# Issue order of one DMA queue in a strip-wise attention and feed-forward kernel: input and residual loads, stores and stack copies rearranged

### Which function is being tuned?

```python
x = x + conv_ref(_ln_c(x), ...)       # x: (2, 96, 256, 256)
#   qs: 64 queries of each window; ks, vs: unfold_windows, 144 keys
#   attn = softmax(qs @ ks^T + rel_pos_emb(qs)); out = proj(attn @ vs)
t = _to_tokens(x)
t = t + _L0_ffn_ref(_ln_t(t), ...)    # 96 -> 384 -> 96, relu
x = _from_tokens(t, x)
```

### What does the change do?

The exp that each load waits for is altered: input pieces 0 to 2 go behind exps 1, 2 and 3 of the 16 (before: 1, 3 and 5); all four residual pieces and then input pieces 3 to 6 go behind exp 16 (before: piece c behind exp 2c+1, residual pieces with pieces 3 to 6). The first store comes behind the K and Q copies of heads 3 to 5 and ahead of their position-logit copies; the other three follow those. The placing of the left-over values moves from ahead of the stores to between the two copies of the maxima.

```diff
-            def stack_parts(a):
-                for half in range(2):
+            def stack_parts(a, half, kinds):
...
-            def store(i):
-                for f in range(NQ):
-                    sp.wait_ge(f_out, nth(i, NQ, f + 1))
-                    sp.dma_start(y_strips[i, :, f * N:(f + 1) * N], y_sb[:, f % 2, :]).then_inc(f_stored[f % 2], 16)
+            def store(i, f):
+                sp.wait_ge(f_out, nth(i, NQ, f + 1))
+                sp.dma_start(y_strips[i, :, f * N:(f + 1) * N], y_sb[:, f % 2, :]).then_inc(f_stored[f % 2], 16)
...
             def load_x_during_attn(i):
                 sp.wait_ge(ln_xc, nth(i + 2, NL, 0))
-                for c in range(NK):
-                    sp.wait_ge(exp_done, nth(i, 2 * QUADS, 2 * c + 1))
+                for c in range(3):
+                    sp.wait_ge(exp_done, nth(i, 2 * QUADS, c + 1))
                     load_x_chunk(i + 2, c)
-                    if c >= NK - NQ:
-                        load_residual(i, c - NK + NQ)
+                sp.wait_ge(exp_done, nth(i, 2 * QUADS, 2 * QUADS))
+                for f in range(NQ):
+                    load_residual(i, f)
+                for c in range(3, NK):
+                    load_x_chunk(i + 2, c)
...
             with sp.Fori(0, STRIPS - 1) as i:
                 load_x_during_attn(i)
-                stack_parts(i + 1)
+                stack_parts(i + 1, 0, slice(0, 4))
+                stack_parts(i + 1, 1, slice(0, 2))
+                store(i, 0)
+                stack_parts(i + 1, 1, slice(2, 4))
+                for f in range(1, NQ):
+                    store(i, f)
+                load_valid(i + 2)
+                stack_max(i + 1, 0)
                 place_left(i + 1)
-                store(i)
-                load_valid(i + 2)
-                stack_max(i + 1)
+                stack_max(i + 1, 1)
```

More of the change, by code:

```diff
@@ L288, in stack_parts @@
                             (lh_stacked, NK + 2 * NQ, OWS, ((lh_hi, q_stack, R_LH), (lh_lo, q_stack, R_LH + OWS))),
-                            (lw_stacked, NP, DH, ((lw_hi, q_stack, R_LW), (lw_lo, q_stack, R_LW + DH)))):
+                            (lw_stacked, NP, DH, ((lw_hi, q_stack, R_LW), (lw_lo, q_stack, R_LW + DH))))[kinds]:
                         if half == 0:
@@ L333, in load_valid, with stack_max @@
                 sp.dma_start(x_hi[C:C + 1, :], x_valid[b, :, :]).then_inc(valid_loaded, 16)
[L335 to L341, removed]
+            def stack_max(a, g):
+                sp.wait_ge(nm_done, nth(a, 2, g + 1))
+                first = MP[0] * 128 // QN
+                groups = (slice(0, first), slice(first, QG))[g]
+                sp.dma_start(q_stack[R_MAX:R_MAX + 1, groups, :, :].rearrange("o g h (j t) -> o (g h j) t", t=128),
+                             nm[g][:, :]).then_inc(nm_stacked[g], 16)
             sp.wait_ge(ln_xc, NL)
@@ L345, in _ @@
                 load_x_chunk(1, c)
-            stack_parts(0)
+            stack_parts(0, 0, slice(0, 4))
+            stack_parts(0, 1, slice(0, 4))
             place_left(0)
             load_valid(1)
-            stack_max(0)
+            stack_max(0, 0)
+            stack_max(0, 1)
             with sp.Fori(0, STRIPS - 1) as i:
                 load_x_during_attn(i)
-                stack_parts(i + 1)
+                stack_parts(i + 1, 0, slice(0, 4))
[6 more added lines that the diff above has]
+                stack_max(i + 1, 0)
                 place_left(i + 1)
-                store(i)
-                load_valid(i + 2)
-                stack_max(i + 1)
+                stack_max(i + 1, 1)
             for f in range(NQ):
                 load_residual(STRIPS - 1, f)
-            store(STRIPS - 1)
+            for f in range(NQ):
+                store(STRIPS - 1, f)
             sp.wait_ge(valid_loaded, 16 * STRIPS)
```

### What did one profiled run look like?

How to read it: one execution, slowest core, us unless ns; L and a number is a source line. 1 busy time by engine, 2 the same in 40 slices (tenths; PEclk the granted TensorE clock), 3 DMA queues, 4 the chain that set the end, 5 groups by cost and what they waited for, 6 DMA issues and landing times.

```text
span 6528.9 us, 236191 instructions
## 1 busy us (share of the span) xinstructions
PE 5539.4 (85%) x94480; PEld 3729.1 (57%) x94480; DVE 5125.0 (78%) x8688; ACT 3706.5 (57%) x5618; POOL 2115.7 (32%) x1804
## 2 busy tenths in 40 slices
PE   5888888888888888888888888888888888888887
PEld 2655656556556555565555655655655555555555
DVE  4787777877877778778777788787787878877877
ACT  3555555555555555555555555555555555555555
POOL 0232333423423323234232342342332332332333
PEclk8999899999999999999999999999999999999999
DMA  3434344344343443444434434434344344344342
GB/s 70 79 77 80 70 78 82 74 82 79 78 82 73 78 81 76 78 77 80 82 66 79 82 75 83 80 77 83 74 83 79 77 81 80 78 80 80 77 80 56
DMA packets 380144, 506.69 MB, mean 78 GB/s; under 512 B 96936, under 2 KB 273657, under 8 KB 379298
## 3 DMA queue, kind: packets, MB, share of 16 engines
q1 hardware_dynamic: 379298, 492.96, 40.2%
HBM read 133.62 MB, written 50.33 MB: 28 GB/s over the span
## 4 chain that ended last, share of the span: by engine, by line
PE 64%; issue 14%; DVE 13%; ACT 6%; SPq 1%; DVEq 1%; DMA 1%; POOL 0%; ACTq 0%; POOLq 0%
PE ps L374 18%; PE ps L593 6%; DVE mx L1048 6%; PE ps L561 6%; PE ps L645 5%; PE ps L587 4%; PE ps L391 4%; PE ps L513 4%; PE ps L665 3%; PE ps L550 3%; PE ps L398 3%; PE ps L567 3%; DVE r L1130 2%; PE ps L630 2%; ACT lnv L809 2%
## 5 line engine op out<-in xcount | busy, mean ns | idle before, releaser
L1204 POOL TENSOR_TENSOR arena<-arena 128x448 f16<-128x448 f32 (+1 forms) x1024 | 1229.5, 1223 | 367.3 <-ACT arena L888 364.9
L1070 DVE TENSOR_TENSOR arena<-arena 128x704 f16<-128x704 f32 (+1 forms) x1024 | 1096.6, 1107 | 319.9 <-ACT arena L888 317.9
L1214 POOL TENSOR_TENSOR z<-y,bq 96x512 f16<-96x512 f16 x256 | 277.4, 1084 | 3217.2 <-ACT y L937 3208.3
L888 ACT ACTIVATE arena<-ps 128x1152 f32<-128x1152 f32 (+1 forms) x1024 | 946.9, 968 | 566.5 <-PE ps L561 559.6
L859 ACT CAST arena<-ps 96x512 f16<-96x512 f32 (+2 forms) x1216 | 726.4, 603 | 950.4 <-PE ps L374 918.3
L1048 DVE TENSOR_REDUCE mx<-ps 128x3 f32<-128x432 f32 x2048 | 1111.7, 600 | 151.4 <-PE ps L513 144.9
L1027 DVE TENSOR_TENSOR arena<-ps,arena 96x512 f16<-96x512 f32 (+2 forms) x1216 | 793.4, 671 | 433.3 <-ACT arena L859 431.9
L513 PEld LDWEIGHTS ps<-k_stack,q_stack 106*64 106x64 f16 x12288 | 407.9, 110 | 755.0 <-DVE mx L1048 540.7
L513 PE MATMUL ps<-k_stack,q_stack 106*64 106x144 f16 x12288 | 634.5, 232 | 181.3 <-DVE mx L1048 127.3
L593 PE MATMUL ps<-v_main,arena 128*64 128x33 f16 x24576 | 660.0, 186 | 129.0 <-issue 128.3
L593 PEld LDWEIGHTS ps<-v_main,arena 128*64 128x64 bf16 (+1 forms) x24576 | 614.1, 116 | 145.4 <-issue 145.1
(11 more groups left out here) (133 smaller groups left out, 11819.2 us busy)
## 6 DMA issues: line engine op xcount, KB each, us to landing
q_stack<-arena SPq DMA_DIRECT2D x1920, 64.0 KB, 2.4
k_stack<-arena SPq DMA_DIRECT2D x1152, 99.0 KB, 4.1
x_in<-in_x_strips SPq DMA_DIRECT2D x390, 192.0 KB, 2.5
x_res<-in_x_queries SPq DMA_DIRECT2D x256, 192.0 KB, 2.7
y_strips<-y_sb SPq DMA_DIRECT2D x256, 192.0 KB, 2.2
q_stack<-arena SPq DMA_DIRECT2D x768, 48.0 KB
v_left<-v_tmp SPq DMA_DIRECT2D x512, 51.0 KB, 1.9
x_in<-in_x_strips SPq DMA_DIRECT2D x65, 36.0 KB, 1.8
```

Of the source, the lines that this page charges most:

```text
L888: activation(p32[q % NPS][:, cols].rearrange("p (b n) -> p b n", b=len(banks)), ps[:, banks[0]:banks[0] + len(banks), 0:H * 64], ACT.Exp). ...
L1070: tt(p_lo[q % NPS][:, cols], p32[q % NPS][:, cols], hi[:, cols], ALU.subtract).then_inc(plo_dve, 1)
L1204: tt(p_lo[q % NPS][:, cols], p32[q % NPS][:, cols], hi[:, cols], ALU.subtract)\
```

### What were the times without the change?

| what | before |
|---|---|
| time, median of 3 | 6512.8 us (6506.42 to 6514.31) |
| profiled execution, its own time / span | 6530.66 / 6528.9 us |
| TensorE / VectorE / ScalarE / GpSimd busy | 85% / 78% / 57% / 32% |
| granted TensorE clock, mean | 0.957 |
| chain that ended last: PE / issue / DVE / ACT / DMA | 64% / 14% / 13% / 6% / 1% |
| DMA moved | 506.69 MB, mean 78 GB/s |
| GpSimd output add (L1218), idle before it for the stores | 322.5 us in 256 |

### What happened to the run time?

The edit saved 0.64% of the run time.

| what | before | after |
|---|---|---|
| time, median | 6506.42 us (7 runs, 6492.48 to 6532.02) | 6463.72 us (7 runs, 6456.07 to 6484.86) |
| ratio to before, 95% interval | | 0.9936 [0.9916, 0.9957] |
| profiled execution, its own time / span | 6530.66 / 6528.9 us | 6456.07 / 6454.3 us |
| granted TensorE clock, mean | 0.957 | 0.967 |
| a strip, mean of 63 | 99.98 us | 98.78 us |

The kernel became faster by 0.64%, 42.7 us. The two profiled executions lie further apart, 74.6 us, since that of before was one of the slower and that of after the fastest of their runs; so sizes taken from the traces overstate a typical run, by about 74.6 to 42.7.

The account below looks back on a forecast made before the run. TensorE and VectorE were taken to limit attention together. A gain of 0.4 to 0.6 us less 0.2 us for the burst, about 0.35 us over 63 strips, took 22 us off 6512.8: 6491 us, range 6430 to 6545.

Parts of the forecast that it names:

- The stands are instructions that arrive late behind the loads: In attention's value products, TensorE's 0.73, 0.92 and 1.49 us pauses were taken for late instructions; they sum to 3.1 us a strip.
- VectorE hides most of the gain; 0.4 to 0.6 us a strip: In attention, VectorE leaves only about 0.4 us idle in 12 us, so only 0.4 to 0.6 us a strip was counted.
- The burst behind the last exp costs 0.2 us: Eight transfers come together behind the last exp, where TensorE is fully busy; 0.2 us a strip was charged for stalls.
- The stores bring nothing; the maxima don't wait: Freeing GpSimd's 322.5 us idle counts nothing; last stack copies end near 3058.5 instead of 3055.9, before the maxima near 3062.
- The slower ending: The burst starves TensorE for 1 us in the last two quads' values, VectorE winning nothing: 63 us more, 6576 us; slower 0.25.

### Why was the prediction right, and where it was off?

The forecast was 6491 us with 6430 to 6545, faster at 0.50; measured were 6463.72 us and 0.64%. The direction and the place were right, the size was half of what came: 22 us forecast, 42.7 us measured. The range reached past the time of before, so that the time fell into it says little.

**The cause.** Input and residual loads issued during the last quads of attention made TensorE's stands longer (pauses over 0.3 us inside the value products, where the program has no semaphore wait), and behind those its granted clock fell from 2.4 to 1.2 GHz for several microseconds in half of the strips. With the new load order alone the kernel took 0.9917 of before; with the new store order alone 1.0040. Between the two traces attention went from 31.33 to 30.11 us a strip, 1.22 us. Of this the clock has 0.46 to 0.64 us and the standing the rest. The upper figure comes from sorting the strips: the clock fell late in attention in 31 of 63 strips, which took 1.52 us more than the others (32.10 against 30.58), and then in 3 that took 2.37 us more, so 0.75 us a strip less 0.11. In the strips where it held, attention went from 30.58 to 29.99 us, 0.59, beside 0.57 us less standing in the first five quads (2.44 to 1.87). The lower figure takes account of the longer standing in the strips where the clock fell (3.31 against 2.91 us before): all standing went from 3.11 to 2.35 us, and if each microsecond of it counts in full, 0.76 us are standing and 0.46 the clock.

**The stands are instructions that arrive late behind the loads.** Borne out in part. In the records of before, each of the 208 stands of all 64 strips ends a near constant time behind the end of the nearest transfer of an instruction block: 1.40 us in the median, 1.27 to 1.53 us for eight in ten; after, 216 stands at 1.39 us. Their number hardly changed, their mean length went from 954 to 696 ns. So the stands hang on instruction transfers, and the loads only lengthen them: 2.35 of 3.11 us a strip stay with hardly a load about. That the loads make all 3.1 us of them was the misreading. The stand at the end of the third quad's value products shows what the loads do. It comes in every strip, on average 0.91 us into these products in both traces, and lasts 1.26 us before and 0.75 after. The transfer that ends it took 1.16 us before and 1.03 after, and the stand ends 1.38 and 1.36 us behind it; but it started only 0.37 us ahead of the products before, and 0.74 us ahead after. So 0.37 of the 0.51 us are a later start of the transfer and 0.13 a longer transfer. With one of the four pairs of loads (an input and a residual piece) back behind the seventh exp the start was late again, 0.43 us ahead, and the stand 1.13 us long; with the three other pairs back, which are issued later, it was 0.76 us ahead and 0.76 us long. The link to the instruction transfers is read from these times; no run changed the transfers themselves. Added copies from DRAM to DRAM brought the loss back and more (1.0148), so neither writes to SBUF nor a wait for the data is needed. Whether the transfers queue behind the loads in the DMA engines or in memory is open. The Trainium skill, "Runtime: NRT & Kernel Launch", section "Instruction fetch mechanics", says that each engine's sequencer fetches its instructions through a DMA queue of its own in 16 KiB blocks, the cost of crossing into a new block being "mostly hidden". The block size agrees with the trace (830 packets, 13.60 MB); the hiding does not hold in the value products, by the stands above. The prediction also had each stand follow an input and a residual piece. Of its three stands, which began at 3087.79, 3091.40 and 3095.18 us, all began ahead of the residual piece beside them (3088.54, 3091.84 and 3095.32), and the first ahead of its input piece too (3088.04).

**VectorE hides most of the gain; 0.4 to 0.6 us a strip.** This step failed. VectorE was busy 5.93 of 6 us before and is 5.93 of 6 us after, and yet the quads became shorter. A share near one was not a floor: VectorE's two subtractions of low halves took 2.32 us in the sixth quad before and 2.16 after, so its busy time shrank with the quad. In the strips where the clock held, 0.57 us less standing went with 0.59 us less time. That this 0.59 lies within the forecast 0.4 to 0.6 is luck: the forecast took 3.1 us of stands away and hid most of it, while about 0.6 us went away and showed. That nothing at all is hidden isn't shown, though: from strip to strip within the kernel before, a microsecond more standing went with 0.49 us more time (a fit over 63 strips, with the time at the low clock as the second term).

**The clock.** It was not in the sum at all, though PEclk 0.83 and DMA 0.15 stood in one of its rows, and at 0.46 to 0.64 us a strip it is about half of the gain. Kernels with some of the loads put back among the last quads, and the new order of stores, show how easily it falls: with the four residual pieces back the kernel took 1.0003 of before, with one pair back behind the seventh exp 0.9987, with the other three pairs 1.0018; in each the clock fell in 24 to 28 strips against 3. The Trainium skill, "TensorE: Matmul & The Clock Gate", section "Part 1: The HAM clock gate (the "warmup" mystery)", says that the array's clock is gated by how busy TensorE has been and knows the two rates 1.2 and 2.4 GHz. The trace agrees: 1.00 and 0.50 are the levels, and in one strip of before the 0.50 follows a 1.95 us stand. No run held the standing and changed the clock, but the strips of two kernels come close. With the four residual pieces back, the 28 strips in which the clock fell stood 2.57 us and the others 2.65, and they took 32.00 against 30.68 us; with the DRAM to DRAM copies it was 2.76 against 2.98 us of standing and 32.95 against 31.20 us of attention. So the lower clock goes with 1.3 to 1.8 us a strip without more standing. In the first of them the longest stand of a strip was 1.58 us where the clock fell and 1.09 where it held.

**The burst behind the last exp costs 0.2 us.** It cost nothing that shows: the last two quads' value products took 1.91 and 1.37 us before, 1.90 and 1.30 after.

**The stores bring nothing; the maxima don't wait.** Right as to the gain. GpSimd's 322.5 us wait was not on the path: gone, its next wait for ScalarE grew from 401.7 to 658.9 us. The last stack copies came 2.1 us later (forecast 2.6) and the stage kept its median of 17.67 us. But with the stores' order changed alone the kernel took 1.0040 [1.0019, 1.0062], so it isn't free; why is open. In all six kernels with the new order of stores the first quad took 4.62 to 4.83 us, against 4.46 before and 4.51 with the new load order alone.

**The slower ending** priced at 6576 us, a starved burst, didn't come.

### What carries over to other kernels?

Where TensorE runs many small matmuls, look for stands inside a group that has no wait in it, and look at what the DMA engines do then. Here it paid to move bulk loads that had slack behind them, to behind the last exp, where wider matmuls stand between the value products and projections follow: the last two quads' value products and the 5.6 us of projections took no longer with the loads there. Price a stand with the clock that follows it, by splitting the repeats into those where it fell and those where it held. An engine busy 5.93 of 6 us is not yet a floor, and a wait removed from an engine off the path only moves to its next wait. And compare a kernel that puts one part of a change back with kernels that share its other parts: the residual loads put back seemed to lose the whole gain when held against the kernel before (1.0003), but the scale for them ran from the changed kernel (0.9936) to the one with only its new store order (1.0040), and on it they lost two thirds.

### What did the runs show of the hardware?

Transfers from DRAM to DRAM, which no engine waits for, slowed a kernel by 2.1% (ratios to before 0.9936 and 1.0148) and what changed was attention, with more standing and more time at the lower clock: it took 32.50 us a strip against 30.11 and the other stages kept their times (19.96 us output projection in both). In the third quad's value products an instruction block's transfer started 0.37 us later where bulk loads had been issued shortly ahead of it, and took 0.13 us longer, and TensorE's pause grew by the sum of both. In the one trace of each kernel the number of strips in which the clock fell is soon at its full height, while the time goes on growing with the loads (neighbours overlap in their intervals, the ends don't): with 384 KB, 768 KB, 996 KB and all of the 1380 KB of loads a strip back among the last quads, with the same order of stores, the clock fell in 24, 28, 25 and 24 of 63 strips, against 3 with none, while the ratios to before were 0.9987, 1.0003, 1.0018 and 1.0040, against 0.9936.
